# A Mamba-2 block and a ternary FFN on one core: closing stage with one late clip and ScalarE in it, state decay and gate moved up in short slots, z's low half on GpSimd in the last half step

## The edit

Three places are touched. In the Mamba loop, GpSimd decays the state right after the mask in slots without a unit, instead of last, and VectorE handles the gate ahead of z's low half in those slots. In the last half step (all slots without units) GpSimd makes z's low half, after the mask. In the closing stage, ScalarE reads magnitude and sign straight from PSUM, the clip comes once, after the truncation, and ScalarE does the normalising with a shift that GpSimd makes.

```diff
--- before.py
+++ after.py
@@ -453,6 +453,17 @@

                 pool.sem_inc(sem["waited"], 1)

+            def z_low(m):
+                pool.wait_ge(sem["zh"], m + 1)
+                pool.wait_ge(sem["outp"], m)
+                low(zt_l[:, :, :], by_tile(z[:, :]), zt_h[:, :, :], "zl")
+
+            def decay_state(hs, c, tb):
+                pool.wait_ge(sem["yoff"], 7 * hs + c)
+                pool.wait_ge(sem["s_new"], 7 * hs + c)
+                pool.tensor_tensor(heads(state[:, :]), heads(state[:, :]), per_head(tb[:, 3, c, :]),
+                                   ALU.mult).then_inc(sem["s_dec"], 1)
+
             def out_scale(hs):
                 pool.wait_ge(sem["raw_in"], 16 * (2 * hs + 2))
                 carry_wait()
@@ -551,6 +562,11 @@
                         if c < NCH - 1 or more:

                             mask(n + 1, (c + 1) % 2, 8 * g + (8 * half + c + 1) // 2 + 1)
+                        unit = c in UNIT_SLOTS and UNIT_SLOTS.index(c) < units(half, last)
+                        if n > SLOTS - NCH:
+                            z_low(n - 1)
+                        if 0 < c < NCH - 1 and not unit:
+                            decay_state(hs, c, tb)
                         if not start and n <= SLOTS - NCH:
                             square_sum(n - 1, (c - 1) % NCH, n <= NCH)
                         s = split_in(c, half, last)
@@ -566,12 +582,8 @@
                             out_low(hs)
                         if 2 <= c < 2 + XT and more:
                             gate_low(hs + 1, c - 2)
-                        if 0 < c < NCH - 1:
-                            k = 7 * hs + c
-                            pool.wait_ge(sem["yoff"], k)
-                            pool.wait_ge(sem["s_new"], k)
-                            pool.tensor_tensor(heads(state[:, :]), heads(state[:, :]), per_head(tb[:, 3, c, :]),
-                                               ALU.mult).then_inc(sem["s_dec"], 1)
+                        if 0 < c < NCH - 1 and unit:
+                            decay_state(hs, c, tb)
                         if last and half == 1 and c >= 2:
                             first_scale(c - 2)
                             if c >= 3:
@@ -999,7 +1011,7 @@
                         hs = 2 * g + half
                         start = first and half == 0 and c == 0
                         unit = UNIT_SLOTS.index(c) if c in UNIT_SLOTS and UNIT_SLOTS.index(c) < units(half, last) else None
-                        if not start:
+                        if not start and unit is not None:
                             z_low(n - 1)
                         if unit is not None:
                             no = unit_no(g, half, unit)
@@ -1013,6 +1025,8 @@
                             gate_silu(3)
                         if n + XT < PARTS:
                             gate_silu(n + XT)
+                        if not start and unit is None and n <= SLOTS - NCH:
+                            z_low(n - 1)
                         if unit is not None:
                             taps(conv_no(no), w, dst, (3,))
                         if c > 0:
@@ -1299,7 +1313,7 @@
 def ffn(nc, sb, o):
     acc, ssq, ident, mhalf, unit_raw, unit_wh, unit_wl = (o[k] for k in ("acc", "ssq", "ident", "mhalf", "unit_raw", "unit_wh", "unit_wl"))
     xt_h, xt_l, bn, mv, veps, rstd, psum = (o[k] for k in ("xt_h", "xt_l", "bn", "mv", "veps", "rstd", "psum"))
-    w_unit, w_down, out, x1, main = (o[k] for k in ("w_unit", "w_down", "out", "x1", "sem"))
+    w_unit, w_down, out, x1, shift, main = (o[k] for k in ("w_unit", "w_down", "out", "x1", "shift", "sem"))
     NEXT = PRE + 10 * (GROUPS - 1) + XT
     inner = ExitStack()
     with inner:
@@ -1308,7 +1322,7 @@

         names = (
             "f_in0 f_in1 down0 down1 f_tanh f_gated f_v f_clip f_abs f_sign f_round f_over f_floor f_q f_dh f_dl "
-            "f_down f_dv f_dabs f_dsign f_dround f_dover f_dfloor f_dq f_stats2 f_veps2 f_rstd2 f_ln f_out stored"
+            "f_down f_dabs f_dsign f_dround f_dover f_dfloor f_dq f_dclip f_stats2 f_veps2 f_rstd2 f_shift2 f_ln f_out stored"
         ).split()
         sem = {n: inner.enter_context(nc.semaphore(n)) for n in names}
         q = t("q", [128, FT, TOK], F32R)
@@ -1377,6 +1391,9 @@
             for c in range(NCH):
                 pool.wait_ge(sem["f_veps2"], c + 1)
                 pool.tensor_tensor(rstd[:, c:c + 1], veps[:, c:c + 1], mhalf[:, c:c + 1], ALU.pow).then_inc(sem["f_rstd2"], 1)
+                pool.wait_ge(sem["f_rstd2"], c + 1)
+                pool.tensor_scalar(shift[:, 0, c:c + 1], mv[:, c, 0:1], rstd[:, c:c + 1], -1.0, ALU.mult, ALU.mult
+                                   ).then_inc(sem["f_shift2"], 1)
                 pool.wait_ge(sem["f_ln"], c + 1)
                 pool.tensor_tensor(acc[:, c, :], acc[:, c, :], x1[:, c, :], ALU.add).then_inc(sem["f_out"], 1)

@@ -1409,11 +1426,25 @@
                 act.activation(sign[:, :], v[:, :], ACT.Sign).then_inc(sem["f_sign"], 1)
             down_high(0, 0, 0)
             tiles(act, tile)
+
+            def out_norm(c):
+                act.wait_ge(sem["f_shift2"], c + 1)
+                act.activation(acc[:, c, :], acc[:, c, :], ACT.Identity, bias=shift[:, 0, c:c + 1], scale=rstd[:, c:c + 1]
+                               ).then_inc(sem["f_ln"], 1)
+
+            act.wait_ge(sem["f_q"], FT)
             for c in range(NCH):
-                act.wait_ge(sem["f_dv"], c + 1)
                 s = slice(512 * (c % 2), 512 * (c % 2) + 512)
-                act.activation(mag[:, s], v[:, s], ACT.Abs).then_inc(sem["f_dabs"], 1)
-                act.activation(sign[:, s], v[:, s], ACT.Sign).then_inc(sem["f_dsign"], 1)
+                act.wait_ge(sem["f_down"], c + 1)
+                if c >= 2:
+                    act.wait_ge(sem["f_dover"], c - 1)
+                act.activation(mag[:, s], psum[:, (c + 4) % 8, :], ACT.Abs, scale=128.0).then_inc(sem["f_dabs"], 1)
+                if c >= 2:
+                    act.wait_ge(sem["f_dq"], c - 1)
+                act.activation(sign[:, s], psum[:, (c + 4) % 8, :], ACT.Sign).then_inc(sem["f_dsign"], 1)
+                if c:
+                    out_norm(c - 1)
+            out_norm(NCH - 1)

         @block.vector
         def _(dve):
@@ -1443,41 +1474,17 @@
             tiles(dve, tile)
             dve.wait_ge(sem["f_q"], FT)

-            def clip_top(c):
+            for c in range(NCH):
                 s = slice(512 * (c % 2), 512 * (c % 2) + 512)
-                dve.wait_ge(sem["f_down"], c + 1)
-                if c >= 2:
-                    dve.wait_ge(sem["f_dsign"], c - 1)
-                    dve.wait_ge(sem["f_dq"], c - 1)
-                dve.tensor_scalar(v[:, s], psum[:, (c + 4) % 8, :], 128.0, 127.0, ALU.mult, ALU.min).then_inc(sem["f_v"], 1)
-
-            def clip_bottom(c):
-                s = slice(512 * (c % 2), 512 * (c % 2) + 512)
-                dve.wait_ge(sem["f_v"], FT + c + 1)
-                dve.tensor_scalar(v[:, s], v[:, s], -128.0, None, ALU.max).then_inc(sem["f_dv"], 1)
-
-            def norm_int8(c):
-                dve.wait_ge(sem["f_rstd2"], c + 1)
-                dve.tensor_scalar(acc[:, c, :], acc[:, c, :], mv[:, c, 0:1], rstd[:, c:c + 1], ALU.subtract, ALU.mult
-                                  ).then_inc(sem["f_ln"], 1)
-
-            clip_top(0)
-            clip_bottom(0)
-            for c in range(NCH):
-                truncate(acc[:, c, :], slice(512 * (c % 2), 512 * (c % 2) + 512), c, "d")
-                if c:
-                    norm_int8(c - 1)
-                if c + 1 < NCH:
-                    clip_top(c + 1)
+                truncate(whole[:, s], s, c, "d")
                 dve.wait_ge(sem["f_dq"], c + 1)
+                dve.tensor_scalar(acc[:, c, :], whole[:, s], 127.0, -128.0, ALU.min, ALU.max).then_inc(sem["f_dclip"], 1)
+                dve.wait_ge(sem["f_dclip"], c + 1)
                 dve.bn_stats(bn[:, c, :], acc[:, c, :]).then_inc(sem["f_stats2"], 1)
-                if c + 1 < NCH:
-                    clip_bottom(c + 1)
                 dve.wait_ge(sem["f_stats2"], 2 * c + 1)
                 dve.bn_aggr(mv[:, c, :], bn[:, c, :]).then_inc(sem["f_stats2"], 1)
                 dve.wait_ge(sem["f_stats2"], 2 * c + 2)
                 dve.tensor_scalar(veps[:, c:c + 1], mv[:, c, 1:2], LN_EPS, None, ALU.add).then_inc(sem["f_veps2"], 1)
-            norm_int8(NCH - 1)

         @block.tensor
         def _(pe):
```

## The computation

```python
def mamba(h, in_proj_w, conv_w, conv_b, dt_bias, A_log, D, norm_w, out_proj_w):   # 1024 tokens x 512
    gate, hBC, dt = split(h @ in_proj_w.T)                   # 8192, 8192 + 2*8*128, 128
    x, B, C = split(silu(causal_conv4(hBC) + conv_b))        # 128 heads of 64, 8 groups of state 128
    dt = softplus(dt + dt_bias); A_dt = -exp(A_log) * dt
    ...                                                      # in 8 chunks of 128 tokens:
    Y_diag = (C @ B.T * exp(segment_sum(A_dt))) @ (x * dt)
    Y_off = C @ state * exp(cumsum(A_dt))                    # state carried from chunk to chunk, decayed
    y = Y_diag + Y_off + D * x
    y = y * rsqrt(mean(y ** 2) + eps) * norm_w * silu(gate)
    return y @ out_proj_w.T

def ffn(x, w_gate, w_up, w_down):                            # ternary weights, inner size 1376
    xf = x / 128.0
    inter = silu(xf @ w_gate.T) * (xf @ w_up.T)
    inter_q = trunc(clip(inter * 128.0, -128.0, 127.0)).astype(int8)
    down = inter_q.astype(float32) @ w_down.T
    return trunc(clip(down * 128.0, -128.0, 127.0)).astype(int8)

x = x + layernorm(mamba(layernorm(x), ...))
x = x + layernorm(ffn(layernorm(x), ...))
```

## The kernel as it stood

| what | value |
|---|---|
| median of three runs | 1855.31 us |
| the profiled execution's own time | 1855.33 us |
| its span | 1853.6 us |
| busy: PE | 1790.4 us (97%) |
| busy: DVE | 1489.7 us (80%) |
| busy: POOL | 1253.8 us (68%) |
| busy: ACT | 987.1 us (53%) |
| granted PE clock, mean | 0.991 |

### Profiler output for the unedited kernel

The page is one execution under the profiler, slowest core; times in us unless marked ns, Lnnn a source line. Parts: engine busy times, 40 slices in busy tenths (PEclk is TensorE's granted clock), DMA queues, the critical chain, the costliest instruction groups (busy, mean ns, idle before and its releaser), DMA issues. The chain is left out here.

```text
span 1853.6 us, 28577 instructions
## 1 busy us (share of the span) xinstructions
PE 1790.4 (97%) x9796; PEld 1415.6 (76%) x9796; DVE 1489.7 (80%) x2088; ACT 987.1 (53%) x2103; POOL 1253.8 (68%) x1195
## 2 busy tenths in 40 slices
PE   6999999999999999999999999999999999988996
PEld 5777777777777777777777777777777777776884
DVE  6688787887887887888788888887888878785778
ACT  5565555565555555555556565555555555543431
POOL 3766768677676767676768677676777776753433
PEclk9999999999999999999999999999999999999998
DMA  3432233232323232332323332323223323412211
GB/s 110 145 100 95 91 103 98 94 100 82 113 78 106 89 111 94 97 98 94 106 90 96 108 101 63 112 97 106 86 97 112 97 89 102 127 41 74 68 35 46
DMA packets 115167, 173.67 MB, mean 94 GB/s; under 512 B 13008, under 2 KB 76880, under 8 KB 110928
## 3 DMA queue, kind: packets, MB, share of 16 engines
q1 hardware_dynamic: 115024, 171.85, 29.4%
HBM read 166.44 MB, written 5.24 MB: 93 GB/s over the span
## 5 line engine op out<-in xcount | busy, mean ns | idle before, releaser
L635 ACT ACTIVATE abc<-abc,tabs 128x128 f32<-128x128 f32 x1024 | 312.7, 388 | 35.0 <-POOL abc L494 35.0
L819 DVE SCALAR_TENSOR_TENSOR xch<-psum,cw,xch 128x1023 f32<-128x1023 f32 x186 | 238.0, 1280 | 84.2 <-ACT xch L602 81.9
L1078 PE MATMUL psum<-xt_h,unit_wh 128*128 128x512 f32 (+1 forms) x664 | 260.8, 393 | 2.5 <-DVE xt_l L303 1.4
L1078 PE MATMUL psum<-xt_h,unit_wl 128*128 128x512 f32 (+1 forms) x664 | 258.5, 389 | 0.0
L1078 PE MATMUL psum<-xt_l,unit_wh 128*128 128x512 f32 (+1 forms) x664 | 258.3, 389 | 0.0
L494 POOL TENSOR_SCALAR_AFFINE_SELECT abc<-abc 128x1024 f32<-128x1024 f32 x128 | 173.2, 1353 | 108.6 <-DMA abc<-acs_scratch 108.5
L548 POOL TENSOR_TENSOR xdt<-xtok,tabs 128x512 f32<-128x512 f32 x128 | 194.1, 1516 | 59.4 <-ACT xtok L640 59.3
L846 DVE TENSOR_TENSOR abc<-abc,gb 128x1024 f32<-128x1024 f32 x128 | 214.8, 1678 | 23.4 <-ACT gb L643 21.0
L544 POOL TENSOR_TENSOR xdec<-xtok,tabs 128x512 f32<-128x512 f32 x112 | 138.0, 1232 | 119.3 <-ACT xtok L640 119.1
L1078 PE MATMUL psum<-out_wh,zt_h 128*128 128x512 f32 x512 | 213.9, 418 | 3.3 <-DVE zt_l L862 3.2
L1078 PE MATMUL psum<-xt_h,gate_wh 128*128 128x512 f32 x512 | 206.6, 403 | 0.0
(11 more groups left out here) (180 smaller groups left out, 4157.4 us busy)
## 6 DMA issues: line engine op xcount, KB each, us to landing
abc<-acs_scratch SPq DMA_DIRECT2D x128, 512.0 KB, 4.5
row_decay<-decay_scratch SPq DMA_DIRECT2D x224, 128.0 KB, 3.2
unit_raw<-w_unit SPq DMA_DIRECT2D x79, 256.0 KB, 2.8
raw<-w_out SPq DMA_DIRECT2D x16, 1026.0 KB, 7.6
raw<-w_gate SPq DMA_DIRECT2D x16, 1024.0 KB, 4.8
f_raw<-w_unit SPq DMA_DIRECT2D x20, 256.0 KB, 2.7
down_raw<-w_down SPq DMA_DIRECT2D x11, 256.0 KB, 3.0
acc<-x SPq DMA_DIRECT2D x2, 1024.0 KB, 6.6
```

The source lines that it names most:

```text
L635: last = act.activation(abc[c % 2][:, h, :], abc[c % 2][:, h, :], ACT.Exp, bias=tabs[half][:, 0, c, h:h + 1])
L819: dve.scalar_tensor_tensor(dst[:, j:TOK], prod[:, 0:TOK - j], w[:, 3 - j:4 - j], dst[:, j:TOK], ALU.mult, ALU.add).then_inc(sem["tap"], 1)
L1078: mm = pe.matmul(dst, a, b, start=(first and i == 0), stop=(last and i == n - 1))
```

## Expected

TensorE was taken to bound the Mamba loop and VectorE the closing stage. The sum was 1855.3 - 7.5 (closing stage) + 19 (loop) = 1866.8; predicted 1866 us, range 1848 to 1877, with chance 0.70 of slower.

## Measured

The edit cost 1.2% of the run time.

The changed kernel takes 1877.66 us (median of 4 runs, 1875.50 to 1879.82), the kernel before beside it 1856.21 us: ratio 1.0117, 95% interval 1.0099 to 1.0134. It is slower by about 21 us; the profiled execution took 1878.14 us.

A forecast was written before the change was run, and what follows sets the result against it.

The forecast's parts named there:

- TensorE has no slack behind the unit's low half: Mamba loop, short slots: decay now precedes the low half; odd slots 2 and 5 start about 1 us later, even 0.1, 0.5.
- VectorE's waits for the decay: Mamba loop: VectorE's wait of some 3 us for the decay goes, but it is off TensorE's path.
- The rival: Mamba loop: GpSimd, freed from VectorE's displaced operations, makes low halves early enough; closing gain only, 1848 us; faster given 0.23.
- The earlier gate "gives back at most a few tenths": Mamba loop: gate handled earlier gives back at most a few tenths of a us, in slots whose end the low half sets.
- The loop's cost: Mamba loop: about 2.6 us lost for two half steps, 19 us over the loop.
- The closing stage brings 7.5 us: Closing stage: VectorE needs about 4.2 us a chunk, below TensorE's 4.98; last magnitude starts about 1835.5, saving some 7.5 us.
- The last half step counts as nothing, 3 us either way: Last half step: GpSimd takes a 1.3 us subtraction, VectorE loses one of 0.7; counted as nothing, 3 us either way.

## Review

### Why the prediction was right in direction and wrong in size

Forecast were 1866 us in a range of 1848 to 1877, slower; measured were 1877.66. The Mamba loop runs in half steps of eight slots; slots 2, 5 and 7 are short, as TensorE makes no convolution unit there. The main cause of the outcome is the one forecast: in short slots GpSimd decays the state ahead of the low half of the next unit's weights, for which TensorE waits. With that order alone undone the kernel took 1862.42 us, 15.2 less. The second cause is VectorE's gate ahead of z's low half: with it alone undone the kernel took 1869.74 us, 7.9 less. With both undone it took 1852.94, below the kernel before (1856.08 beside it). So the decay alone costs 16.8 us, and the gate 7.9 on top of it.

- **TensorE has no slack behind the unit's low half: right.** About 1 us was forecast for slots 2 and 5 of the odd half steps and 0.1 and 0.5 for the even ones; with only the decay moved (the gate's order undone), measured were 0.98, 0.98, 0.21 and 0.67. Before the change the low half ended less than 0.1 us ahead of the matmul that needs it, and the delay came through in full. In part that is luck: in the slot 5 looked at, the decay took 1.47 us where 1.03 was reckoned, but the mask ahead of it took 1.09 in place of 1.54. VectorE's waits for the decay fell from 120.0 us in 49 places to 25.4 in 23, and the short slots grew all the same, as forecast. The rival, that GpSimd makes the low halves early enough and only the closing gain is left, did not come: TensorE now waits 7.8 us in 13 places for them.
- **The earlier gate "gives back at most a few tenths": the step that failed in the loop.** It did remove TensorE's wait for the gate (5.8 us before), but it delayed z's low half, which TensorE needs soon after, and waits for that rose from 3.2 us in 2 places to 18.2 in 29. The forecast counted slots 2 and 5 only. In slot 7 of the even half steps the gate itself has to wait 0.58 us for ScalarE's tanh; VectorE took its operations in the order of the program, so z's low half stood behind a wait as well as behind 0.6 us of work, and the slot grew by 0.93 us. The loop's cost was put at 19 us and measured as 24.7 (1877.66 - 1852.94).
- **The closing stage brings 7.5 us: the mechanism was right, a term was mis-sized.** VectorE's time for a chunk was put at 4.2 us, with 0.44 for the clip that now comes late, after the truncation; that is the length of such an operation where GpSimd is idle. The late clip falls upon GpSimd's add of the chunk before and takes 1.4 us, so a chunk takes 5.1 us, more than TensorE's 4.98, and the stage gained 2.4 us. With the add held back until the next clip was done, and both loop orders undone, the clip took 0.43 us, and the stage took 10.7 us behind the last down matmul in place of 18.2 before: the forecast 7.5 us. The trace of before had the warning. The FFN's clip of 1024 columns takes 1.28 us while GpSimd subtracts, and 0.69 the one time that GpSimd is idle:

```profile
1752.79 1.29 POOL L1371 TENSOR_TENSOR unit_wl<-f_raw,unit_wh 128x512 fp32r<-128x512 f32 x1 [2.29 <-ACT unit_wh L1388]
```

```profile
1753.35 1.28 DVE L1441 TENSOR_SCALAR v<-v 128x1024 f32<-128x1024 f32 x1
...
1796.87 0.69 DVE L1441 TENSOR_SCALAR v<-v 128x1024 f32<-128x1024 f32 x1
```

- **The last half step counts as nothing, 3 us either way: consistent, but not shown apart.** No run undoes it alone. With both loop orders back, so that it alone stands ahead of the FFN, the FFN's first tanh starts at 1682.19 against 1681.87 before; in two further runs with the same loop it starts at 1682.22 and 1679.01.

Put together, 1856.2 + 24.7 - 2.4 = 1878.5, against 1877.66 measured. As the 24.7 is itself taken from the measured time, this shows only that the closing stage's 2.4 us account for most of the 3 us that remain as a gain with both orders undone. The range missed by 0.7 us, because both failed terms erred to the same side, 5.7 us in the loop and 5.1 in the closing stage.

### What to carry to other kernels

When an operation is moved up on an engine that takes its operations in the order of the program, list everything that it now stands ahead of, and for each the margin to its reader on the bottleneck engine; a margin of 0.1 us was none here. Do this for every kind of slot, not for one or two of them, and count what the moved operation itself waits for, not only its length. Where GpSimd and VectorE both work on SBUF, take an operation's length from a row where the other engine does what it will do then, and try moving one of the two in time before rewriting either.

### What the runs showed of the hardware

A VectorE operation that collides with a GpSimd add does not slow down in proportion: it seems to stand until the add is over. In the changed kernel the last clip, with one operand, started at 1868.29, beside an add that ended at 1869.37 (1867.86 + 1.51), and ended 0.29 us after it; alone it takes 0.43. Rewritten with two SBUF operands, the clip ended 0.55 us after its add (1834.81 + 1.53 = 1836.34, clip to 1836.89); alone that form takes 0.69. With the add held back until the next clip was done, bn_stats, with one operand, ran beside the add at its usual 0.69 us, and the one-operand rounding behind it was stretched from 0.43 to 0.68, again ending 0.29 us after the add. The add pays too: in the changed kernel it takes 1.51 to 1.55 us where it meets VectorE, and 1.26 in the last chunk, where VectorE has nothing left to do.

The Trainium skill, page "SBUF — State Buffer", section "Who interferes with whom", says that GpSimd shares its SBUF ports with VectorE's second pair, that whoever comes first holds it for the whole instruction, and that both tensor_scalar in its two-port mode and an operation with two SBUF inputs, the latter against a GpSimd instruction that reads SBUF, contend. The rows agree for both forms of the clip (1.37 to 1.41 us against 0.43, and 1.63 to 1.67 against 0.69); that the one-operand clip runs in the two-port mode no row here shows. By that page the two-operand clip could not have escaped the add, and it did not.
